# A graph layer's last two groups finished apart: one on GpSimd, one by halves

## The diff under test

The difference, its scaling and the result of group 408 are computed by GpSimd, on 125 x 256 elements each, and stored by a transfer of their own. For group 409, TensorE signals each half of six matmuls, ScalarE takes sigmoid and tanh by halves, VectorE takes the argument and the blend by halves in an order of its own, and each half has its own store. The left-out part of the diff declares the new semaphores.

```diff
@@ -84,6 +84,10 @@
 
 def entry_of(t):
     return next(i for i in range(t, ENTRIES) if direct_at(i) is None and tile_at(i) == t)
+
+
+def is_last(r, s):
+    return isinstance(r, int) and r * BODY + s == GROUPS - 1
 
 
 def exists(r, s):
...
@@ -244,7 +261,7 @@
                     if not (isinstance(r, int) and (ahead[0] * BODY + ahead[1]) // TRIO >= TRIOS):
                         sp.wait_ge(aggregated, r * BODY + s + TRIO)
                         load_adj(*ahead)
-                if s % 2 == 1:
+                if s % 2 == 1 and not is_last(r, s):
                     at = (s - 1) % TAIL_SLOTS
                     sp.wait_ge(result_ready, r * (BODY // 2) + s // 2 + 1)
                     sp.dma_start(out[r * (BODY // 2) + s // 2],
@@ -252,8 +269,19 @@
                         .then_inc(result_stored[s // 2 % 2], 16)
 
             over_groups(sp, step)
+            at = (LAST - 2) % TAIL_SLOTS
+            sp.wait_ge(single_result_ready, 1)
+            sp.dma_start(out[GROUPS // 2 - 1, :, 0:2 * HIDDEN],
+                         result[:, at, :, :].rearrange("p q c -> p (q c)")).then_inc(single_stored, 16)
+            for q in range(2):
+                sp.wait_ge(half_result_ready, q + 1)
+                sp.dma_start(out[GROUPS // 2 - 1, :, (2 + q) * HIDDEN:(3 + q) * HIDDEN], result[:, at + 1, q, :])\
+                    .then_inc(half_stored[q], 16)
             for s in range(2):
-                sp.wait_ge(result_stored[s], 16 * len(range(s, GROUPS // 2, 2)))
+                sp.wait_ge(result_stored[s], 16 * len(range(s, GROUPS // 2 - 1, 2)))
+            sp.wait_ge(single_stored, 16)
+            for q in range(2):
+                sp.wait_ge(half_stored[q], 16)
 
         @block.gpsimd
         def _(pool):
@@ -300,6 +328,18 @@
                     ).then_inc(rows_loaded[slot], 16)
 
             over_groups(pool, step)
+
+            at, row = (LAST - 2) % TAIL_SLOTS, (LAST - 2) % ROW_SLOTS
+            pool.wait_ge(new_ready, GROUPS - 1)
+            pool.tensor_tensor(diff[0:HALF, at, :, :], rows[0:HALF, row, :, H_AT:ROW], new[0:HALF, at, :, :],
+                               ALU.subtract).then_inc(single_diff_ready, 1)
+            pool.wait_ge(single_diff_ready, 1)
+            pool.tensor_tensor(diff[0:HALF, at, :, :], diff[0:HALF, at, :, :],
+                               rz[0:HALF, at, :, HIDDEN:2 * HIDDEN], ALU.mult).then_inc(single_scaled_ready, 1)
+            pool.wait_ge(single_scaled_ready, 1)
+            pool.wait_ge(result_stored[(LAST - 2) // 2 % 2], 16 * len(range((LAST - 2) // 2 % 2, GROUPS // 2 - 1, 2)))
+            pool.tensor_tensor(result[0:HALF, at, :, :], diff[0:HALF, at, :, :], new[0:HALF, at, :, :],
+                               ALU.add).then_inc(single_result_ready, 1)
 
         @block.tensor
         def _(pe):
@@ -405,7 +445,10 @@
                         last = nc.tensor.matmul(pair[0:HALF, q * BANK:q * BANK + GATES * HIDDEN],
                                                 x[:, x_slot, 2 * n + q, 0:HALF], w[:, n, :],
                                                 start=False, stop=(k == len(terms) - 1), skip_group_check=True)
-                last.then_inc(gates_summed, 1)
+                    if is_last(r, s):
+                        last.then_inc(half_summed, 1)
+                if not is_last(r, s):
+                    last.then_inc(gates_summed, 1)
 
             pe.wait_ge(row_ready, 2 * (DIRECT_AT + (DIRECT - 1) * DIRECT_STEP + 1))
             aggregate(0, 0)
@@ -515,8 +558,17 @@
                     seed(*ahead)
 
             over_groups(act, step)
-            sigmoids(FULL_ROUNDS, LAST - 1)
-            tanh(FULL_ROUNDS, LAST - 1)
+
+            at, pair = (LAST - 1) % TAIL_SLOTS, gate_ps[(LAST - 1) % PAIRS]
+            for q in range(2):
+                act.wait_ge(half_summed, q + 1)
+                if q == 0:
+                    act.wait_ge(result_ready, GROUPS // 2 - 2)
+                nc.scalar.activation(rz[0:HALF, at, q, :], pair[0:HALF, q * BANK:q * BANK + 2 * HIDDEN], ACT.Sigmoid)\
+                    .then_inc(half_rz_ready, 1)
+                act.wait_ge(half_arg_ready, q + 1)
+                nc.scalar.activation(new[0:HALF, at, q, :], new[0:HALF, at, q, :], ACT.Tanh)\
+                    .then_inc(half_new_ready, 1)
 
         @block.vector
         def _(dve):
@@ -638,9 +690,38 @@
                     blend(*later(r, s, -3))
 
             over_groups(dve, step)
-            argument(FULL_ROUNDS, LAST - 1)
-            difference(FULL_ROUNDS, LAST - 2)
-            blend(FULL_ROUNDS, LAST - 2)
+
+            at, row, pair = (LAST - 1) % TAIL_SLOTS, (LAST - 1) % ROW_SLOTS, gate_ps[(LAST - 1) % PAIRS]
+
+            def half_argument(q):
+                dve.wait_ge(half_rz_ready, q + 1)
+                nc.vector.tensor_tensor(new[0:HALF, at, q, :], rz[0:HALF, at, q, 0:HIDDEN],
+                                        rows[0:HALF, row, q, GH_N:H_AT], ALU.mult).then_inc(half_gated_ready, 1)
+                dve.wait_ge(half_gated_ready, q + 1)
+                nc.vector.tensor_tensor(new[0:HALF, at, q, :],
+                                        pair[0:HALF, q * BANK + 2 * HIDDEN:q * BANK + 3 * HIDDEN],
+                                        new[0:HALF, at, q, :], ALU.add).then_inc(half_arg_ready, 1)
+
+            def half_scaled(q):
+                dve.wait_ge(half_new_ready, q + 1)
+                nc.vector.tensor_tensor(diff[0:HALF, at, q, :], rows[0:HALF, row, q, H_AT:ROW],
+                                        new[0:HALF, at, q, :], ALU.subtract).then_inc(half_diff_ready, 1)
+                dve.wait_ge(half_diff_ready, q + 1)
+                nc.vector.tensor_tensor(diff[0:HALF, at, q, :], diff[0:HALF, at, q, :],
+                                        rz[0:HALF, at, q, HIDDEN:2 * HIDDEN], ALU.mult).then_inc(half_scaled_ready, 1)
+
+            def half_result(q):
+                dve.wait_ge(half_scaled_ready, q + 1)
+                nc.vector.tensor_tensor(result[0:HALF, at, q, :], diff[0:HALF, at, q, :],
+                                        new[0:HALF, at, q, :], ALU.add).then_inc(half_result_ready, 1)
+
+            half_argument(0)
+            half_scaled(0)
+            half_argument(1)
+            dve.wait_ge(result_stored[(LAST - 2) // 2 % 2], 16 * len(range((LAST - 2) // 2 % 2, GROUPS // 2 - 1, 2)))
+            half_result(0)
+            half_scaled(1)
+            half_result(1)
```

More of the change, by code:

```diff
@@ L193, in build @@
         result_stored = [sem(f"result_stored{s}") for s in range(2)]
+        half_summed = sem("half_summed")
+        half_rz_ready = sem("half_rz_ready")
+        half_gated_ready = sem("half_gated_ready")
+        half_arg_ready = sem("half_arg_ready")
+        half_new_ready = sem("half_new_ready")
+        half_diff_ready = sem("half_diff_ready")
+        half_scaled_ready = sem("half_scaled_ready")
+        half_result_ready = sem("half_result_ready")
+        single_diff_ready = sem("single_diff_ready")
+        single_scaled_ready = sem("single_scaled_ready")
+        single_result_ready = sem("single_result_ready")
+        single_stored = sem("single_stored")
+        half_stored = [sem(f"half_stored{q}") for q in range(2)]
         emb_v = emb.rearrange("(t p r) h -> t p r h", p=128, r=2)
```

## The computation

```python
hidden = emb[items]
input_in = A[:, :, :n] @ (hidden @ w_in.T + b_in) + b_iah
input_out = A[:, :, n:] @ (hidden @ w_out.T + b_out) + b_oah
gi = concatenate([input_in, input_out], axis=2) @ w_ih.T + b_ih
gh = hidden @ w_hh.T + b_hh
i_r, i_i, i_n = split(gi, 3)
h_r, h_i, h_n = split(gh, 3)
resetgate = sigmoid(i_r + h_r)
inputgate = sigmoid(i_i + h_i)
newgate = tanh(i_n + resetgate * h_n)
return newgate + inputgate * (hidden - newgate)
```

## Baseline

| | before |
|---|---|
| median time of three runs, us | 1417.27 |
| the profiled execution: time, span, us | 1417.8, 1416.0 |
| PE busy | 1395.9 us (99%) |
| DVE busy | 1121.5 us (79%) |
| ACT busy | 1008.6 us (71%) |
| POOL busy | 845.5 us (60%) |
| share of the chain that ended last | PE 96%, DMA 2%, DVE 1% |

### Its profile

The page is one execution under the profiler, slowest core; times in us unless marked ns, Lnnn a source line. Parts: engine busy times, 40 slices in busy tenths (PEclk is TensorE's granted clock), DMA queues, the critical chain, the costliest instruction groups (busy, mean ns, idle before and its releaser), DMA issues.

```text
span 1416.0 us, 29688 instructions
## 1 busy us (share of the span) xinstructions
PE 1395.9 (99%) x8968; PEld 1392.1 (98%) x8968; DVE 1121.5 (79%) x2014; ACT 1008.6 (71%) x2157; POOL 845.5 (60%) x863
## 2 busy tenths in 40 slices
PE   8998999999999999999999999999999999999998
PEld 8998999999999999999999999999999999999998
DVE  7995877877877877877877877877877877877877
ACT  3333777777777777777777777777777777777776
POOL 4002776666666666666666666666666666666660
PEclk9999999999999999999999999999999999999999
DMA  9998999999999999999999999999999999999993
GB/s 336 413 407 324 349 372 346 334 340 338 332 338 335 337 328 333 336 333 337 338 337 339 331 338 326 337 339 329 337 337 334 336 329 332 342 332 330 339 341 108
DMA packets 166951, 473.62 MB, mean 334 GB/s; under 512 B 31232, under 2 KB 81984, under 8 KB 166912
## 3 DMA queue, kind: packets, MB, share of 16 engines
q0 software_dynamic: 65296, 320.31, 65.9%
q1 hardware_dynamic: 93856, 113.04, 24.7%
q10 hardware_dynamic: 7760, 39.78, 6.9%
HBM read 380.73 MB, written 92.27 MB: 334 GB/s over the span
## 4 chain that ended last, share of the span: by engine, by line
PE 96%; DMA 2%; DVE 1%; issue 0%; SPq 0%; ACT 0%; ACTq 0%; POOL 0%; DVEq 0%; POOLq 0%
PE gate_ps L405 60%; PE agg_ps L388 29%; PE gate_ps L339 5%; DMA emb_rows<-emb 1%; PE agg_ps L326 1%; DMA table<-rows 1%; DMA bias_tab<-b_tab 0%; DMA rows<-table,near_index 0%; DVE rows L549 0%; DVE diff L616 0%; DVE result L622 0%; SPq L220 0%; DVE clamped L581 0%; SPq L214 0%; DVE new L597 0%
## 5 line engine op out<-in xcount | busy, mean ns | idle before, releaser
L297 POOL DMA_INDIRECT rows<-table,near_index x812 | 823.6, 1014 | 501.0 <-issue 215.6
L405 PE MATMUL gate_ps<-w_high,x_high 128*125 128x384 f32 x1640 | 594.1, 362 | 1.1 <-ACT gate_ps L480 1.1
L405 PE MATMUL gate_ps<-w_high,x_low 128*125 128x384 f32 x1640 | 555.1, 338 | 0.0
L405 PE MATMUL gate_ps<-w_low,x_high 128*125 128x384 f32 x1640 | 551.5, 336 | 0.0
L388 PE MATMUL agg_ps<-adj,rows 125*128 125x150 f32 x3280 | 486.7, 291 | 5.3 <-DMA rows<-table,near_index 5.3
L388 PEld LDWEIGHTS agg_ps<-adj,rows 125*128 125x128 f32 x3280 | 464.4, 189 | 5.7 <-DMA rows<-table,near_index 5.6
L472 ACT ACTIVATE x_high<-agg_ps 128x500 fp32r<-128x500 f32 x410 | 243.9, 595 | 171.7 <-PE agg_ps L388 169.2
L490 ACT ACTIVATE rz<-gate_ps 125x512 f32<-125x512 f32 x410 | 244.7, 597 | 146.0 <-PE gate_ps L405 144.8
L597 DVE TENSOR_TENSOR new<-rz,rows 125x256 f32<-125x256 f32 x410 | 174.9, 427 | 193.0 <-ACT rz L490 183.0
L589 DVE TENSOR_TENSOR x_low<-agg_ps,x_high 128x500 fp32r<-128x500 f32 x410 | 279.1, 681 | 52.4 <-ACT x_high L472 11.9
L405 PEld LDWEIGHTS gate_ps<-w_high,x_high 128*125 128x125 f32 x1640 | 305.3, 186 | 1.4 <-DVE x_low L589 1.4
(11 more groups left out here) (41 smaller groups left out, 441.1 us busy)
## 6 DMA issues: line engine op xcount, KB each, us to landing
out<-result SPq DMA_DIRECT2D x205, 256.0 KB
adj<-adjacency SPq DMA_DIRECT2D x548, 75.0 KB
table<-rows ACTq DMA_DIRECT2D x49, 768.0 KB, 7.5
rows<-table,near_index POOLq DMA_INDIRECT x812, 6.5
adj<-adjacency SPq DMA_DIRECT2D x274, 37.5 KB
emb_rows<-emb SPq DMA_DIRECT2D x49, 128.0 KB, 7.4
item<-items POOLq DMA_DIRECT2D x1, 432.0 KB, 6.1
w_all<-w_ih ACTq DMA_DIRECT2D x1, 384.0 KB, 4.6
```

The lines of the kernel that those rows point to most:

```text
L297: pool.indirect_dma_start(out=rows[:, slot, q, :], out_offset=None, in_=table, in_offset=bass.IndirectOffsetOnAxis(ap=near_index[:, part, ...
L405: last = nc.tensor.matmul(pair[0:HALF, q * BANK:q * BANK + GATES * HIDDEN], x[:, x_slot, 2 * n + q, 0:HALF], w[:, n, :], start=False, stop ...
```

## Measured

About level: a run takes 0.25% more time than it did.

| | before | changed |
|---|---|---|
| median time, ten runs each, us | 1419.12 (1417.23 to 1420.74) | 1422.08 (1421.01 to 1425.65) |
| ratio of the times, 95% interval | 1 | 1.0025 (1.0017 to 1.0033) |
| profiled execution: time, span, us | 1417.8, 1416.0 | 1421.37, 1419.0 |
| the last matmul ends, us | 1409.35 | 1409.23 |
| the last result is ready, us | 1413.54 | 1414.38 |

The change made the kernel slower by 0.25% by the ratio, some 3.5 us; the two medians differ by 2.96 us. The kernel before was run again beside the changed one, so its median over ten runs differs from the 1417.27 us of the first three. The end of the last matmul (its start and its length in the timeline added) differs by 0.12 us between the two traces, so the loss lies behind it: 9.77 - 6.65 = 3.12 us.

What follows compares the result with a forecast made beforehand. TensorE, busy 99% of the span, was taken to bound the kernel; only the stretch behind its last matmul changes. There 0.15 us more for the halves less 0.5 for the store gave -0.35 us, so 1416.9 us, range 1416.0 to 1418.2.

Steps and rivals of the forecast that it cites:

- Group 408 on GpSimd ... three passes ... end by 1411.5, ahead of the halves: Tail on GpSimd: from 1409.3, three passes over 256 elements at two to three times the memset's rate end by 1411.5.
- The halves' chain: VectorE behind the last matmul: ten passes 3.0 us, gaps 0.3, exposed tanhs 0.4; ends near 1413.7, 0.15 us later.
- the smaller last store: End of the kernel: 64 KB should need about 0.3 us where 256 KB took some 0.8, saving 0.5 us.
- The ten passes and two tanhs: Group 409 behind the last matmul: 3.0 us of VectorE passes, 0.3 of gaps, some 0.4 of exposed tanh, 3.7 us.
- the signal of the first half: TensorE's signal six matmuls early, about 1.05 us ahead; little expected, VectorE still starts that half near 1410.04.
- The way to slower that was named: GpSimd's passes, or its first, take about 2.2 us each and hold up SyncE's stores: 1420.3 us; slower got chance 0.03.

## Looking back

### Why the prediction was wrong

The forecast was no change, 1416.9 us within 1416.0 to 1418.2; the kernel took 1422.08 us, 0.25% more than before. **The main cause is the drain of GpSimd at the end of the block.** It ended 6.9 us behind GpSimd's last pass, and the other engines wait for it before the kernel ends; with the block built without this drain and all else of the change kept, the kernel took 1418.99 us, level with the kernel before. Before the change it stood behind the last gather and was over 24 us before the end; the change put three passes on GpSimd into the last microseconds and so moved the drain to the end. Behind the last matmul, the parts, in the order in which they were taken out, add up to the whole difference of the traces:

| part | us | from |
|---|---|---|
| GpSimd's drain at the end | +2.46 | changed kernel 9.77 us behind the last matmul, without the drain alone 7.31 |
| GpSimd's passes beside VectorE's | +1.10 | 7.31 without the drain, 6.21 with GpSimd's passes left out |
| halves, signals, smaller last store, and no blend of group 408 on VectorE | -0.44 | 6.21 with GpSimd's passes left out, 6.65 before |
| sum | +3.12 | 9.77 - 6.65 |

In the changed kernel itself the path that ends last is GpSimd's: its passes ended 2.63 us behind the last matmul, its drain 6.94 us later, and the span 0.20 us after that, 9.77 us in all. VectorE's longer chain is hidden behind the drain there; its 1.10 us show once the drain is gone.

Of the 5.2 us between the forecast and the measured time 1.85 are not the change's: the forecast counts from 1417.27 us, the median of three runs, and the kernel before took 1419.12 over ten.

- **"Group 408 on GpSimd ... three passes ... end by 1411.5, ahead of the halves": the step that failed.** The passes were a little longer than forecast (two to three times the memset's cost for an element makes 1.4 to 2.1 us; they took 0.72, 1.05 and 0.72, 2.49 in all) and ended at 1411.86, still ahead of the first half's result, which was ready at 1413.26. What the step left out is everything an engine owes besides its passes. It treated GpSimd as free once its result was there, and did not look at how the program ends. The record was in the trace of the kernel before, on the line of the block's scope: a drain of GpSimd of 12.5 us, over at 1391.7 us, 9 us behind the last gather (which ended at 1382.78). With a late pass of 0.10 us added to the kernel before, and nothing else, the kernel took 1423.16 us, a ratio of 1.0033 (1.0022 to 1.0045): the drain alone makes a loss of this size.
- **The passes were taken to run beside VectorE's at no cost.** They did not. A VectorE pass of 512 elements with both inputs in SBUF took 1.17 us beside GpSimd's and 0.69 without them; one of 128 elements took 0.81 and 0.28. A pass with one input in PSUM, run inside GpSimd's third pass, kept its 0.29. The ends read like passes taken in turn: GpSimd's first at 1409.93, VectorE's blend at 1410.48, GpSimd's second at 1411.07, VectorE's next at 1411.22, each of the last three 0.55, 0.59 and 0.15 us behind the one before, which is 0.13 to 0.14 us less than it takes unhindered (0.69, 0.72 as in GpSimd's third pass, 0.28). The last result was 5.15 us behind the last matmul in the changed kernel and 4.13 with GpSimd's passes left out. The Trainium skill says this in SBUF — State Buffer, section "Who interferes with whom": "A DVE instruction with two SBUF inputs contends with a GpSimd instruction that reads SBUF". The traces agree, with 1.17 against 0.69 us and 0.81 against 0.28.
- **The halves' chain was put 0.15 us later, the smaller last store at 0.5 us saved, 0.35 us net.** With GpSimd's three passes left out, so that nobody computed the blend of group 408, the last result came 0.06 us earlier than before, the end followed it 0.38 us sooner, and the net was 0.44 us. The ten passes and two tanhs took 3.45 us where 3.7 had been put. The terms were off by 0.21 and 0.12 us, and the net by 0.1. The reading behind them held too: the signal of the first half, put 1.05 us early, brings nothing, since VectorE is still in the blend of the pair before; its first pass for group 409 began 0.68 us behind the last matmul in that run and 0.69 before. Even the gain of 0.44 us is not clear of the noise in the time: the ratio was 0.9992 (0.9983 to 1.0002).
- **The way to slower that was named**, GpSimd's passes at 2.2 us each holding up the stores on SyncE, did not happen. SyncE waited 1.0 us for GpSimd's result, ahead of the first half's, and had drained at 1416.2 us.
- **Another suspect, that the halves and SyncE's five closing waits for stores make the loss,** fell: with only GpSimd's drain taken out of the changed kernel all of them stayed, and the ratio to the kernel before was 1.0004 (0.9994 to 1.0014).

What stays open is what GpSimd does in these 6.9 us. No gather was under way any more: the last one was issued some 29 us before. The length was the same behind a tensor pass and behind a memset, and 9.0 us behind the last gather in the kernel before. For most of that time it was no transfer of this core: with the late memset no DMA packet moved after 1415.6 us, and the drain went on to 1421.05.

### What to carry to other kernels

Before giving an engine work in the last microseconds, look at how the program ends: find each engine's drain in the records of the scope's own line, and see how much slack it has to the end. An engine that is idle at the end is not free there; here a pass on GpSimd in the tail, even one of 0.10 us, brought a drain of 6.9 us to the end, more than the whole arithmetic behind the last matmul (4.19 us). Building the block without this drain gave 2.46 us back here; what else the drain guards was not tried. And work moved from a critical engine to a neighbour is worth its passes only if the two don't slow each other: look at which operands lie in SBUF on both sides, since the passes with both inputs there were the ones that lengthened.

### What the runs showed of the hardware

- GpSimd's drain at the end of a block lasted 6.9 us behind its last compute instruction in two kernels (behind a 125x256 pass of 0.72 us and behind a 128x1 memset of 0.10 us). The drains of TensorE, ScalarE and VectorE ended within 0.1 us of their last instruction in the changed kernel, and SyncE's took 7 ns.
- GpSimd's passes over 125x256 float32 elements with two SBUF inputs took 0.72 to 1.05 us beside VectorE's work; VectorE's of that shape took 0.42 alone.
- A VectorE pass over 128 elements took 0.28 to 0.29 us against 0.42 for 256, so a pass cut in two takes 0.57 us. Group 409 by halves, with group 408's blend left out, gave the last result hardly sooner than whole passes with that blend in them (4.13 against 4.19 us behind the last matmul).
